# The router's front part of twelve tiles moved into the last turns of the stage before

**Profile.** The page is one execution under the profiler, slowest core; times in us unless marked ns, Lnnn a source line. Parts: engine busy times, 40 slices in busy tenths (PEclk is TensorE's granted clock), DMA queues, the critical chain, the costliest instruction groups (busy, mean ns, idle before and its releaser), DMA issues.

```text
span 576.4 us, 13262 instructions
## 1 busy us (share of the span) xinstructions
PE 500.1 (87%) x3953; PEld 441.2 (77%) x3953; DVE 407.3 (71%) x1171; ACT 337.3 (59%) x771; POOL 381.6 (66%) x421
## 2 busy tenths in 40 slices
PE   3787999988688885776999991999999999999997
PEld 2456777766344554776999991999999999999996
DVE  5577777777999995646888771577767777777555
ACT  2377566545688995523555540376677766777532
POOL 4632859495697774826777776087777777777743
PEclk9789999989999998557999997799999999999998
DMA  9889960000000000332566732487777777777693
GB/s 318 349 277 329 326 211 3 2 1 1 2 1 2 2 0 0 137 104 82 186 214 236 245 114 104 130 146 139 142 145 142 138 140 144 143 142 106 68 321 134
DMA packets 53122, 78.18 MB, mean 136 GB/s; under 512 B 4928, under 2 KB 46016, under 8 KB 52672
## 3 DMA queue, kind: packets, MB, share of 16 engines
q1 hardware_dynamic: 36784, 54.26, 30.2%
q0 software_dynamic: 15984, 22.03, 20.0%
q10 hardware_dynamic: 288, 1.05, 0.5%
HBM read 35.26 MB, written 42.06 MB: 134 GB/s over the span
## 4 chain that ended last, share of the span: by engine, by line
PE 38%; POOL 12%; issue 7%; DVE 1%; DMA 1%; POOLq 0%; ACT 0%
POOL slots L1266 12%; PE psA L1405 6%; PE psA L1408 6%; PE psA L1406 6%; PE psT L1372 4%; PE psT L1370 3%; PE psY L1425 2%; PE psY L1426 2%; PE psY L1427 2%; PE psY L1429 2%; PE psY L1428 2%; PE psLog L1325 1%; PE psT L1315 1%; DVE w_experts L1715 1%; PE psTab L1425 0%
## 5 line engine op out<-in xcount | busy, mean ns | idle before, releaser
L1277 POOL DMA_INDIRECT sums<-x_tok,ids x87 | 134.1, 1542 | 54.8 <-ACT x_tok L1507 37.7
L1500 ACT ACTIVATE sg<-psA 128x176 f32<-128x176 f32 x151 | 48.0, 318 | 109.5 <-PE psA L1408 109.5
L1676 DVE TENSOR_TENSOR hp_lo<-psT,hp_hi 128x512 fp32r<-128x512 f32 (+1 forms) x151 | 86.7, 574 | 27.2 <-ACT hp_hi L1494 15.1
L1266 POOL DMA_INDIRECT slots<-h_rows,slot x72 | 73.6, 1022 | 35.3 <-issue 35.3
L1494 ACT ACTIVATE hp_hi<-psT 128x512 fp32r<-128x512 f32 (+1 forms) x151 | 76.7, 508 | 19.2 <-PE psT L1372 16.8
L1405 PE MATMUL psA<-w_experts,hp_lo 128*128 x238 | 77.9, 327 | 2.9 <-issue 2.9
L1408 PE MATMUL psA<-w_experts,hp_hi 128*128 x238 | 77.5, 326 | 0.0
L1406 PE MATMUL psA<-w_experts,hp_hi 128*128 x238 | 77.1, 324 | 0.0
L1372 PE MATMUL psT<-ident,act 128*128 128x128 f32 x302 | 58.2, 275 | 1.7 <-DVE act L1667 1.7
L1664 DVE SCALAR_TENSOR_TENSOR act<-psA,share,sg 128x128 f32<-128x128 f32 x87 | 30.5, 351 | 37.9 <-ACT sg L1500 37.6
L517 POOL TENSOR_SCALAR kbd<-k_sb,headmask 128x512 f32<-128x512 f32 x32 | 22.1, 710 | 39.0 <-ACT k_sb L661 38.9
(11 more groups left out here) (267 smaller groups left out, 1507.0 us busy)
## 6 DMA issues: line engine op xcount, KB each, us to landing
slots<-pad_row SPq DMA_DIRECT2D x1, 12528.0 KB, 41.0
x_tok<-slots SPq DMA_DIRECT2D x87, 144.0 KB, 2.6
w_stage<-in_expert_w_dram SPq DMA_DIRECT2D x16, 608.0 KB, 4.6
w_experts<-sums SPq DMA_DIRECT2D x9, 384.0 KB, 6.7
sums<-pad_row SPq DMA_DIRECT2D x2, 1664.0 KB, 13.3
wg_raw<-in_w_gate_dram SPq DMA_DIRECT2D x1, 2048.0 KB, 14.6
x_tok<-in_x_dram SPq DMA_DIRECT2D x1, 1536.0 KB, 10.2
sums<-x_tok SPq DMA_DIRECT2D x1, 1536.0 KB, 5.7
```

The costliest lines, as they stand in the source:

```text
L1266: pool.indirect_dma_start(out=k.slots, out_offset=bass.IndirectOffsetOnAxis(ap=slot[:, n, j:j + 1], axis=0), in_=hrow[:, n, :], in_offset= ...
L1277: pool.indirect_dma_start(out=k.sums[t % SUMS], out_offset=bass.IndirectOffsetOnAxis(ap=ids[:, t % IDS:t % IDS + 1], axis=0), in_=y[t % YB ...
L1500: nc.scalar.activation(sg[m % 2], psGU[m % 2][:, 0:FE], ACT.Silu).then_inc(s_sg, 1)
L1676: nc.vector.tensor_tensor(hp_lo[:, buf, first:, :], psT[buf][:, first:, :], hp_hi[:, buf, first:, :].bitcast(F32), ALU.subtract).then_inc( ...
```

**Timings so far.**

| | before |
|---|---|
| median of three | 577.48 us (574.46 to 577.91) |
| profiled execution, time | 578.15 us |
| profiled execution, span | 576.4 us |
| busy: PE, DVE, ACT, POOL | 87%, 71%, 59%, 66% |
| quantised stage's turns | about 148 to 232 us |
| busy in 148 to 232: PE, DVE, ACT, POOL | 64.9, 73.9, 66.0, 61.3 of 84 us |
| busy in 232.2 to 262.3: PE, DVE, ACT, POOL | 22.3, 16.9, 10.7, 15.2 of 30.1 us |
| mean granted TensorE clock in 232.2 to 262.3 | 0.50 of full speed |

**Task.**

```python
x = x + _L0_xattn_ref(_layernorm(x), ctx_512, ...)
x = x + _L0_attn_ref(_layernorm(x), w_gate, g_gate, w_down, g_down)   # quantised feed-forward
x = x + _L0_ffn_ref(_layernorm(x), gate_w, w_gate, w_up, w_down)      # experts

# _L0_ffn_ref: E = 16 experts of width 176, the best K = 6 for each token
logits = h @ gate_w.T
scores = softmax(logits)
topk_w, topk_idx = top_k(scores, K)
for e in range(E):
    out = silu(h @ w_gate[e].T) * (h @ w_up[e].T) @ w_down[e].T
    y = y + cw[:, e:e + 1] * out          # cw: topk_w at the chosen experts, else 0
```

**Modification.** The statistics of tiles 0 to 11, their inverse deviations, normalised rows, transposes, logits and the logits less their maximum are computed in the quantised stage's last turns; the rows are made by GpSimd, where VectorE made them. The constants of the sort are made at the end of that stage too. The rows' tile now lives through both stages, and the attention's `prob` and `pT` lie in it. The last stage begins with the exponentials of the twelve tiles; only the four dense tiles' rows and logits are made there, their rows on GpSimd. The third expert's split goes from GpSimd to VectorE.

```diff
-        prob = b.sb("prob", [P, 4, HPC * S])
-        pT = b.sb("pT", [P, 2, 4, P])
+        flat_rows = k.hrow[:, :, :].rearrange("p n c -> p (n c)")
+        prob = flat_rows[:, 0:4 * HPC * S].rearrange("p (u f) -> p u f", u=4)
+        pT = flat_rows[:, 4 * HPC * S:4 * HPC * S + 8 * P].rearrange("p (u g q) -> p u g q", u=2, g=4)
...
+        AGGREGATED = (6, 10, 13)
+        INVERSE = (7, 11, 14)
+        ROWS = {8: (0,), 9: (1,), 10: (2,), 11: (3,), 12: (4, 5), 13: (6, 7), 14: (8, 9), 15: (10, 11)}
...
+        row_T = [h[:, :, :].rearrange("p t d -> p (t d)"), sub[:, 0, :, :].rearrange("p h s -> p (h s)")]
+        psTurn = [psRow[:, :], psUp[:, 512:1024]]
+        psLog = psUp[:, 0:TS * E].rearrange("p (n e) -> p n e", e=E)
...
             @block.vector
...
+                def aggregated(part):
+                    need(dve, s_rows, 4 * part + 4)
+                    for n in range(4 * part, 4 * part + 4):
+                        last = nc.vector.bn_aggr(k.mv[:, n, :], k.xstats[:, n, :])
+                    last.then_inc(s_aggr, 1)
...
                         statistics(n - 2)
-                dve.wait_ge(s_rows, NT)
-                for n in range(NT):
-                    nc.vector.bn_aggr(k.mv[:, n, :], k.xstats[:, n, :])
+                    if n in AGGREGATED:
+                        aggregated(AGGREGATED.index(n))
+                aggregated(3)
+                largest = mx[:, :, :].rearrange("p r h -> p (r h)")[:, 0:TS]
+                dve.wait_ge(s_blg, TS // 2)
+                nc.vector.tensor_reduce(largest, psLog, AX.X, ALU.max).then_inc(s_bmx, 1)
+                dve.wait_ge(s_bmx, 1)
+                nc.vector.tensor_tensor(k.logit[:, :, :], psLog, largest.unsqueeze(2).to_broadcast([P, TS, E]),
+                                        ALU.subtract)
...
             @block.gpsimd
...
+                def inverse_deviations(part):
+                    cols = slice(4 * part, 4 * part + 4)
+                    need(pool, s_aggr, part + 1)
+                    nc.gpsimd.tensor_scalar(k.veps[:, cols], k.mv[:, cols, 1], EPS, None, ALU.add).then_inc(s_veps, 1)
+                    need(pool, s_veps, part + 1)
+                    nc.gpsimd.tensor_tensor(k.rstd[:, cols], k.veps[:, cols], k.minus_half[:, cols], ALU.pow
+                                            ).then_inc(s_brstd, 1)
+
+                def routed_row(m):
+                    need(pool, s_brstd, m // 4 + 1)
+                    nc.gpsimd.tensor_scalar(k.hrow[:, m, 0:D], k.x[:, m, :], k.mv[:, m, 0:1], k.rstd[:, m:m + 1],
+                                            ALU.subtract, ALU.mult).then_inc(s_brow, 1)
...
                         input_gained(nc, k, pool, NT + n - 6)
+                    if n in INVERSE:
+                        inverse_deviations(INVERSE.index(n))
+                    for m in ROWS.get(n, ()):
+                        routed_row(m)
+                constants()
...
             @block.scalar
...
+                def routed_out(i):
+                    need(act, s_browT, i + 1)
+                    need(act, s_blg, i - 1)
+                    nc.scalar.activation(row_T[i % 2], psTurn[i % 2], ACT.Copy).then_inc(s_browsb, 1)
...
                         rounded(n - 1)
+                    if 14 <= n < NT + 1:
+                        routed_out(2 * (n - 14))
+                        routed_out(2 * (n - 14) + 1)
+                nc.scalar.preload_act_table(ACT.Exp)
...
             @block.tensor
...
                 for n in range(NT + 2):
                     if n >= 2:
                         h_transposed(n - 2)
                     if n + 1 < NT:
                         up(n + 1, 1)
+                    if n == 14:
+                        routed_turned(0)
+                    if n > 14:
+                        routed_logits(2 * (n - 15))
+                        if n < NT + 1:
+                            routed_turned(2 * (n - 14))
                     if n >= 2:
                         down(n - 2)
+                    if n > 14:
+                        routed_logits(2 * (n - 15) + 1)
+                    if 14 <= n < NT + 1:
+                        routed_turned(2 * (n - 14) + 1)
...
-ON_POOL = 3
+ON_POOL = 2
...
             @block.gpsimd
...
-                for cols in (slice(0, 4), slice(4, NT)):
-                    in_turn(nc.gpsimd.tensor_scalar(veps[:, cols], k.mv[:, cols, 1], EPS, None, ALU.add))
-                    nc.gpsimd.tensor_tensor(rstd[:, cols], veps[:, cols], k.minus_half[:, cols], ALU.pow
-                                            ).then_inc(s_rstd, 1)
...
+                in_turn(nc.gpsimd.tensor_scalar(k.veps[:, TS:NT], k.mv[:, TS:NT, 1], EPS, None, ALU.add))
+                in_turn(nc.gpsimd.tensor_tensor(rstd[:, TS:NT], k.veps[:, TS:NT], k.minus_half[:, TS:NT], ALU.pow))
+                for n in range(TS, NT):
+                    nc.gpsimd.tensor_scalar(dense_rows[:, n - TS, :], k.x[:, n, :], k.mv[:, n, 0:1], rstd[:, n:n + 1],
+                                            ALU.subtract, ALU.mult).then_inc(s_row, 1)
...
             @block.scalar
...
-                nc.scalar.preload_act_table(ACT.Exp)
-                weights_high(0)
-                weights_high(1)
-                for i in range(NP):
+                nc.scalar.activation(ex[:, 0:TS, :], k.logit[:, :, :], ACT.Exp).then_inc(s_ex, 1)
+                for e in range(ON_POOL):
+                    weights_high(e)
+                for i in range(2):
                     rows_out(i)
...
             @block.vector
...
-                for n in range(NT):
-                    row(n)
                 choice()
-                for i in range(TS // 2, NP):
+                for i in range(2):
                     dense_low(i)
+                weights_low(ON_POOL)
                 dense_choice()
```

More of the change, by code:

```diff
@@ L282, in attention_stage @@
                                       "hqTsb", "down", "x2", "rows"))
+        row_T = [h[:, :, :].rearrange("p t d -> p (t d)"), sub[:, 0, :, :].rearrange("p h s -> p (h s)")]
+        psTurn = [psRow[:, :], psUp[:, 512:1024]]
+        psLog = psUp[:, 0:TS * E].rearrange("p (n e) -> p n e", e=E)
+        (s_aggr, s_veps, s_brstd, s_brow, s_browT, s_browsb, s_blg, s_bmx, s_const) = (
+            b.sem("c_" + n) for n in ("aggr", "veps", "rstd", "row", "rowT", "rowsb", "lg", "mx", "const"))
         SCALES = [6 * (p + 1) for p, (first, end) in enumerate(INPUT_PARTS) for n in range(first, end)]
@@ new lines, in routed_row, with constants, in_turn @@
+                def routed_row(m):
+                    need(pool, s_brstd, m // 4 + 1)
+                    nc.gpsimd.tensor_scalar(k.hrow[:, m, 0:D], k.x[:, m, :], k.mv[:, m, 0:1], k.rstd[:, m:m + 1],
+                                            ALU.subtract, ALU.mult).then_inc(s_brow, 1)
+                def constants():
+                    step = [0]
+                    def in_turn(ins):
+                        ins.then_inc(s_const, 1)
+                        step[0] += 1
+                        pool.wait_ge(s_const, step[0])
+                    in_turn(nc.gpsimd.memset(k.ustrict[:, :], 1.0))
+                    nc.gpsimd.affine_select(out=k.ustrict[:, :], in_=k.ustrict[:, :], compare_op=ALU.is_ge, fill=0.0,
+                                            base=-1, pattern=[[1, P]], channel_multiplier=-1)
+                    in_turn(nc.gpsimd.memset(k.base16[:, :], float(P)))
+                    nc.gpsimd.affine_select(out=k.base16[:, :], in_=k.base16[:, :], compare_op=ALU.is_ge, fill=0.0,
+                                            base=-1, pattern=[[1, E]], channel_multiplier=-1)
+                    in_turn(nc.gpsimd.memset(k.incl16[:, :], 1.0))
+                    nc.gpsimd.affine_select(out=k.incl16[:, :], in_=k.incl16[:, :], compare_op=ALU.is_ge, fill=0.0,
+                                            base=0, pattern=[[1, E]], channel_multiplier=-1)
+                    nc.gpsimd.iota(k.iota_e[:, :], pattern=[[1, E]], base=0, channel_multiplier=0,
+                                   allow_small_or_imprecise_dtypes=True)
+                    nc.gpsimd.iota(k.iota_t[:, :], pattern=[[1, BLOCKS]], base=0, channel_multiplier=0,
+                                   allow_small_or_imprecise_dtypes=True)
+                    nc.gpsimd.iota(k.woff[:, BLOCKS:], pattern=[[WS, E]], base=0, channel_multiplier=0)
+                    nc.gpsimd.iota(k.hrow[:, :, ID_COL:ID_COL + 1].bitcast(I32), pattern=[[1, TS], [1, 1]], base=0,
+                                   channel_multiplier=TS)
+                    nc.gpsimd.memset(k.hrow[:, :, ID_COL + 1:], 0.0)
+                    nc.gpsimd.memset(k.ones_b[:, :], 1.0)
@@ L999, in _, with routed_turned, routed_logits @@
                         values(i - 1, 1)
+                def routed_turned(i):
+                    need(pe, s_brow, 2 * i + 2)
+                    if i == 0:
+                        pe.wait_ge(s_qTsb, NT)
+                    if i == 1:
+                        pe.wait_ge(s_silu, NT)
```

(123 more changed lines are left out.)

1 line of the change is left out of this document (removed).

**Effect.** The edit saved 1.1% of the run time.

| | before | after |
|---|---|---|
| median of nine | 577.8 us (574.46 to 579.28) | 570.28 us (568.41 to 574.21) |
| ratio to before | | 0.9892, 95% interval 0.9867 to 0.9917 |
| profiled execution: time, span | 578.15, 576.4 us | 570.23, 568.5 us |
| product of turn 8 starts | 186.29 us | 185.80 us |
| last stage opens | 232.18 us | 243.78 us |

The time fell by 7.5 us, half of the forecast 15.

A forecast was written before the change was run, and what follows sets the result against it. The prediction took the way to the scatter to bound the kernel: 20.2 us gained at the exponentials less 5 us lost in the quantised stage gives 15 us, so 577.5 becomes about 562 us, range 555 to 570.

The forecast's parts named there:

- the forecast 15: Whole kernel: 20.2 us gained at the exponentials less 5 us lost in the quantised stage, 15 us net.
- the way to the scatter bounds the kernel: Last stage, 232.2 us to the first scatter at 262.3: this stretch sets the time; an earlier scatter moves the end.
- the exponentials would begin as the last stage opens: Last stage's start: sorted tiles' rows, transposes and logits leave 232.2 to 252.5 us, so exponentials begin 20.2 us sooner.
- the rows cost 0.48 us each: Quantised stage, turns 7 to 15: GpSimd gets twelve rows at about 0.48 us; with three inverse deviations, 9.6 us.
- 3 us are lost in the turns and 2 in the last ones: Quantised stage: 3 us lost where GpSimd's work exceeds 0.9 us idle a turn, 2 us where copies and transposes interleave.
- GpSimd's rest fits beside the choice: Last stage before the scatter: GpSimd's four dense rows, one inverse deviation and two expert splits fit beside the choice.
- strongest way to the other side: Quantised stage: GpSimd's rows delay its products, nine turns grow over 2 us each, scatter no earlier, about 580 us.

**Why the prediction was wrong.**

The main cause: a normalised row cost GpSimd 1.23 us, not the 0.48 us that the prediction took, and in turns 9 to 15 GpSimd had only 0.4 to 0.8 us to spare ahead of its large product, whose result VectorE waits for in every turn. With the same rows adding the mean, at 0.55 us, the kernel took 559.8 us; with each adding row made twice, 1.10 us, it took 570.4, as much as the change itself (570.3). Adding the mean is another function and serves to time the row; with a negated mean added in all sixteen rows, which is the normalisation again, the kernel took 564.1 us.

- That the way to the scatter bounds the kernel, and an earlier scatter moves the end: right. The first scatter came 5.15 us earlier, the first sorted block's read 5.45, the span is 7.9 us shorter. The remaining 2.4 us lie in the block stage, where TensorE's clock in the first 18.8 us was 0.91 of full speed after and 0.85 before; their cause stays open.
- That the exponentials would begin as the last stage opens, 20.2 us saved: right; they began 0.02 us after it, where before they began 20.3 us after it.
- That the rows cost 0.48 us each: this step failed. The price came from a row of the same shape that adds a column and multiplies by a constant. The rows that were moved subtract a column and multiply by one, and such a row took 1.231 us. Twelve rows cost 14.7 us where 5.8 were counted; the three inverse deviations cost what was counted (0.25 + 1.03 us each). The trace before held a closer row, the attention stage's on GpSimd, at 0.555 us with two columns of scalars; but that stage negates the mean first and adds it, so no row of the trace before shows this subtraction on GpSimd. The closer row:

```profile
L510 POOL TENSOR_SCALAR h<-x_tok,row_less,row_rstd 128x256 f32<-128x256 f32 x16 | 8.8, 555 | 2.4 <-PE psUp L797 2.0
```

- That 3 us are lost in the turns and 2 in the last ones: the mechanism was right, the size was not. The turns from 8 to 15 grew by 11.3 us and the last ones by 0.8, 12.1 in place of 5, because one row no longer fitted into a turn's idle time and two rows asked for 2.4 us. That idle time was itself read too large: 0.9 us is the mean of all sixteen turns, and the products of turns 9 to 15 waited 0.4 to 0.8 us, as these two in the timeline of before did:

```profile
195.88 2.36 POOL L591 TENSOR_TENSOR wd_raw<-wg_raw,g_hid 128x1024 f32<-128x1024 f32 x1 [0.80 <-DVE wg_raw L409]
...
219.09 2.35 POOL L591 TENSOR_TENSOR wd_raw<-wg_raw,g_hid 128x1024 f32<-128x1024 f32 x1 [0.43 <-DVE wg_raw L409]
```

With adding rows, near the assumed price, the turns grew by 4.4 us, most of it in the two turns that also make an inverse deviation, and the last turns took 11.3 us at full clock, less than before the change (13.1 us at 0.80). The loss was then 2.6 us in all where 5 were counted, so the transposes, copies and logits put there cost nothing that the last turns' length shows.
- That GpSimd's rest fits beside the choice: wrong by 3.5 us. From the start of the exponentials to the first scatter it took 13.4 us, 9.8 before; 2.7 us of that stand ahead of the slots and 0.9 behind them. GpSimd's four dense rows, at 1.22 us each, and two weight splits lasted until 256.2 us, 1.1 us past the slots' start. And TensorE was given the dense rows' transposes ahead of the ranks (each token's place within its expert): VectorE's counts were done at 249.1, the ranks' first product began at 251.25, behind transposes that waited for GpSimd's row. With all sixteen rows adding a negated mean the dense rows took 0.55 us each, and this did not win the time back (13.4 us again), since two small VectorE operations then lasted until the weight splits beside them ended.
- The prediction's strongest way to the other side, that each of the nine turns grows by over 2 us and the scatter begins no earlier, came true in part: the seven turns from 8 to 15 grew by 1.6 us on average, and the stage opened 11.6 us later, but the 20.2 us outweighed that.

The sum as measured: the 20.2 us at the exponentials less 3.5 beside the choice and 12.1 in the turns are 4.6 us; with 0.5 us by which the profiled run reached turn 8 earlier, they are the scatter's 5.15 us, within rounding. The measured gain of 1.1% has an interval of 0.8 to 1.3% and so does not settle whether it is over 1%; and at 570.28 us the time lies just outside the range of 555 to 570.

That the loss is GpSimd's time in the turns, and not the mere presence of the rows in these turns, is shown from the other side as well: made by VectorE with the subtraction kept, the same rows gave 562.0 us once two of them were put a turn later, where VectorE did not wait for their inverse deviation, and 571.2 us with that wait of 2.15 us. GPSIMD Engine Reference of the Trainium skill, section 4.1 Engine selection, puts elementwise additions and products on VectorE rather than GpSimd. The traces agree for the single row (1.23 us subtracting and 0.55 adding on GpSimd, 0.40 to 0.44 subtracting on VectorE). The kernel was no faster for it, 562.0 us against 559.8 with adding rows on GpSimd: VectorE was the fuller engine of these turns, busy 30.5 of 32.8 us before the change, GpSimd 25.7.

**What to carry to other kernels.**

Price an operation by a row of the same engine with the same operation, not only the same shape: on GpSimd, adding a negated mean cost less than half of subtracting the mean (0.55 us against 1.23 a row). When work is moved into a pipelined loop, count the idle time of the engine that gets it turn by turn, not as the stage's mean, and which engines wait for it, since the turn grows by all that does not fit. A small wait ahead of the last turns can cost several times its length if TensorE idles through it and its clock is low behind it: with the rows on VectorE, taking away a wait of 2.15 us took 9.2 us off the kernel.

**What the runs showed of the hardware that was not expected.**

- GpSimd's 128x256 row with two columns of scalars took 1.22 to 1.25 us with subtract then multiply and 0.55 with add then multiply, 1.25 and 0.55 in one and the same run; on VectorE the subtracting row took 0.40 us.
- Two small VectorE operations from one buffer of SBUF to another ended 0.12 and 0.07 us after the GpSimd subtraction beside them, in the kernel whose sixteen rows add a negated mean: 1.74 us for one that took 0.26 before, 1.92 for one that took 0.21. SBUF — State Buffer of the Trainium skill, section Who interferes with whom, says that GpSimd and certain VectorE operations hold a shared pair of ports for a whole instruction and block each other; the two ends agree with it (241.01 us against GpSimd's 240.89, 244.23 against 244.16).
- With the rows on VectorE the last turns took 18.4 us at a granted clock of 0.59 after TensorE had idled 2.91 us, and 12.1 us at 1.00 when a wait of 2.15 us ahead of it was gone. The length of the gap alone does not tell the loss: in the change itself TensorE idled 4.11 us in the last turns (232.3 to 236.4 us), and the clock was back at 1.00 some 3 us behind it.
